# A reordered set-up, and U kept in SBUF as channel tile, rank, batch

## The edit

- Set-up, transfers: affine_w comes in one transfer with other rows on each partition (ScalarE's copy of the turned tiles sorts them), the weight is issued by ScalarE's queue, x of batch 0 goes ahead of the wait for it, x of batch 1 is issued behind chunk 4 and not chunk 2, x of batch 2 once chunk 6 is there, and V, the last column block of W_dec and b_dec are issued later.
- Set-up, TensorE: `make_u(0)`, the first early tile and `make_u(1)` come ahead of the norms, each later `make_u` moves one place forward, and 6 filler products go instead of 12.
- `u_all` is [P, CT, GR, B] and not [P, B, CT, GR], so `product_h` reads its 32 columns at a distance of 16 elements.
- The first step: the product h of batch 3 comes behind the first tile of batch 2. ScalarE makes the high parts one tile at a time, ahead of `x1t`.
- The late output: batch 1's has a buffer of its own (`xt_early[0]`), and `turn_late_z`, `add_late_x`, `add_late` and `rank_late_x` change places.
- The last stores are issued by two queues, two quarters of the partitions each.

ScalarE's old `split_x1`, which `keep_x1` and `split_one` replace, and the new order of its copies in the set-up are cut from the diff.

```diff
         ones = sb("ones", [1, B])
-        u_all = sb("u_all", [P, B, CT, GR])
+        u_all = sb("u_all", [P, CT, GR, B])
...
         late_x1 = slots[2][:, NT, :]
-        late_z = u_rows[:, 0:TB * RUN].rearrange("p (n k) -> p n k", k=RUN)
+        late_z = [u_rows[:, 0:TB * RUN].rearrange("p (n k) -> p n k", k=RUN),
+                  xt_early[0][:, :, :].rearrange("p c s -> p (c s)").rearrange("p (n k) -> p n k", k=RUN)]
...
         w_v = weight.rearrange("(n r) (a k) -> a r n k", r=Q, a=QUADS)
-        affine_v = affine_w.rearrange("(a t j) m -> a j t m", a=QUADS, t=CT)
+        affine_v = affine_w.rearrange("(x p) m -> p x m", p=P)
...
                 step(b, last=b == B - 1)
+
+        def store_half(eng, b, m, some_quads):
+            part = slice(m * TB // 2, (m + 1) * TB // 2)
+            eng.wait_ge(end_step, END_OPS * (m + 2))
+            for a in some_quads:
+                eng.dma_start(out_v[b][a][:, part, :], z_blocks[b % 2][quads[a], part, :])\
+                    .then_inc(out_stored[b % 2], 16)
...
             eng.dma_start(cond_rows[:, :], cond).then_inc(cond_loaded, 16)
-            for a in range(QUADS):
-                eng.dma_start(affine_rows[quads[a], :, :], affine_v[a]).then_inc(affine_loaded, 16)
-            for a in range(QUADS):
-                eng.dma_start(w_blocks[quads[a], :, :], w_v[a]).then_inc(weight_loaded, 16)
-            eng.wait_ge(affine_loaded, 16 * QUADS)
+            eng.dma_start(affine_rows, affine_v).then_inc(affine_loaded, 16)
             load_x(0)
+            eng.wait_ge(weight_loaded, 16 * QUADS)
...
                 load_dec(q)
-                if q == 2:
+                if q == 4:
...
-            for b in range(EARLY, EARLY + 4):
+            eng.wait_ge(dec_loaded[(CHUNKS - 2) % DEC_BUFS][MT - 1], 16 * ((CHUNKS - 2) // DEC_BUFS + 1))
+            load_x(EARLY)
+            eng.wait_ge(xt_turned, CT * 2)
+            load_x(EARLY + 1)
+            for b in range(EARLY + 2, EARLY + 4):
...
                 for a in range(QUADS):
-                    eng.dma_start(out_v[e][a], late_z[quads[a], :, :]).then_inc(late_stored, 16)
+                    eng.dma_start(out_v[e][a], late_z[e][quads[a], :, :]).then_inc(late_stored, 16)
...
                 if last:
-                    for n in range(2):
-                        part = slice(n * TB // 2, (n + 1) * TB // 2)
-                        eng.wait_ge(end_step, END_OPS * (n + 2))
-                        for a in range(QUADS):
-                            eng.dma_start(out_v[b][a][:, part, :], z_blocks[b % 2][quads[a], part, :])\
-                                .then_inc(out_stored[b % 2], 16)
+                    for m in range(2):
+                        store_half(eng, b, m, (0, 1))
...
         def _(eng):
+            for a in range(QUADS):
+                eng.dma_start(w_blocks[quads[a], :, :], w_v[a]).then_inc(weight_loaded, 16)
...
                           bias.rearrange("(a c j) -> c a j", a=QUADS, c=CT)).then_inc(cols_loaded, 16)
-            eng.wait_ge(v_zeroed, 1)
-            for g in range(4):
-                eng.dma_start(v_raw[g * GR:g * GR + K, :], v_mat).then_inc(v_loaded, 16)
-            eng.wait_ge(bdec_zeroed, 1)
-            for g in range(4):
-                eng.dma_start(bdec_last[:, g, 0:K], b_dec[C * K:(C + 1) * K].rearrange("(a k) -> a k", a=1))\
-                    .then_inc(bdec_last_loaded, 16)
...
             eng.activation(cols[:, :], h_ps[:, MT * B:MT * B + 2 * CT], ACT.Identity).then_inc(small_kept, 1)
-            eng.dma_start(dec_last[:, :, :], dec_v[:, :, C * K:(C + 1) * K]).then_inc(last_loaded, 16)
-            for a in range(QUADS):
-                eng.dma_start(bdec_col[quads[a], :, :], bdec_v[a]).then_inc(bdec_loaded, 16)
...
                 eng.wait_ge(affine_turned, m + 1)
-                eng.activation(affine_t[:, m, :], y_ps[m][:, :], ACT.Identity).then_inc(affine_kept, 1)
+                eng.activation(affine_t[:, m, :].rearrange("m (t a j) -> m a t j", t=CT, a=QUADS),
+                               y_ps[m][:, :].rearrange("m (a t j) -> m a t j", t=CT, a=QUADS),
+                               ACT.Identity).then_inc(affine_kept, 1)
+            eng.wait_ge(v_zeroed, 1)
+            for g in range(4):
+                eng.dma_start(v_raw[g * GR:g * GR + K, :], v_mat).then_inc(v_loaded, 16)
+            eng.dma_start(dec_last[:, :, :], dec_v[:, :, C * K:(C + 1) * K]).then_inc(last_loaded, 16)
...
-
...
-            keep_w(0)
-            keep_w(1)
-            square_w(0)
-            keep_w(2)
-            square_w(1)
-            keep_w(3)
-            for c in range(2, CT):
+            for c in range(CT):
+                keep_w(c)
+            split_early_x(0, 0)
+            eng.wait_ge(bdec_zeroed, 1)
+            for g in range(4):
+                eng.dma_start(bdec_last[:, g, 0:K], b_dec[C * K:(C + 1) * K].rearrange("(a k) -> a k", a=1))\
+                    .then_inc(bdec_last_loaded, 16)
+            for c in range(1, CT):
+                split_early_x(0, c)
+            keep_rows(0)
+            for c in range(CT):
                 square_w(c)
-            for c in range(CT):
-                split_early_x(0, c)
+            keep_rows(1)
+            eng.wait_ge(v_ordered, 1)
+            eng.activation(v_stat[:, :], v_perm[:, :], ACT.Identity).then_inc(v_hi_done, 1)
...
             stack_h(EARLY)
-            for c0 in range(0, CT, 2):
-                split_x1(EARLY, c0)
+
+            def keep_x1(b, c0):
+                n = b - EARLY
+                eng.wait_ge(x1_done, CT * n + c0 + 2)
+                if n == 0:
+                    eng.wait_ge(xm_lo_done, CT * b + c0 + 2)
+                if n >= 2:
+                    eng.wait_ge(z_ready, NT * (n - 2) + c0 + 2)
+                eng.activation(x1t[b % 2][:, c0:c0 + 2, :], xt_ps[:, c0:c0 + 2, :], ACT.Identity).then_inc(x1_kept, 2)
+
+            def split_one(b, c):
+                eng.wait_ge(x1_done, CT * (b - EARLY) + c + 1)
+                eng.activation(xm_hi[b % 2][:, c, :], xt_ps[:, c, :], ACT.Identity,
+                               scale=s_tab[:, c, b:b + 1]).then_inc(xm_hi_done, 1)
+
+            for c in range(CT):
+                split_one(EARLY, c)
+            keep_x1(EARLY, 0)
+            keep_x1(EARLY, 2)
...
                 scale_y(b, 0)
+                if b == EARLY:
+                    scale_y(b, 1)
                 if not last:
-                    split_x1(b + 1, 0)
-                    scale_y(b, 1)
-                    split_x1(b + 1, 2)
+                    for c0 in range(0, CT, 2):
+                        keep_x1(b + 1, c0)
+                        split_one(b + 1, c0)
+                        split_one(b + 1, c0 + 1)
+                        if c0 == 0 and b > EARLY:
+                            scale_y(b, 1)
...
                         .then_inc(half_scaled, 1)
+                for m in range(2):
+                    store_half(eng, b, m, (2, 3))
...
+            turn_w(0)
+            turn_w(1)
+            turn_w(2)
+            split_w(0)
+            turn_w(3)
+            split_w(1)
...
                                      ALU.mult, ALU.add).then_inc(s_ready, 1)
-            eng.wait_ge(s_ready, 1)
-            eng.tensor_tensor(style_sq[:, :, :], s_tab[:, :, :], s_tab[:, :, :], ALU.mult).then_inc(s_squared, 1)
-
-            turn_w(0)
-            turn_w(1)
-            split_w(0)
-            turn_w(2)
-            split_w(1)
-            turn_w(3)
+            turn_x(0, 0)
             split_w(2)
-            turn_x(0, 0)
+            turn_x(0, 1)
             split_w(3)
-            for c in range(1, CT):
+            split_early_x(0, 0)
+            for c in range(2, CT):
...
             split_early_x(0, CT - 1)
+            eng.wait_ge(s_ready, 1)
+            eng.tensor_tensor(style_sq[:, :, :], s_tab[:, :, :], s_tab[:, :, :], ALU.mult).then_inc(s_squared, 1)
...
                 eng.tensor_tensor(
-                    u_all[:, :, :, k0:k0 + ranks].rearrange("p b t k -> p k t b"),
+                    u_all[:, :, k0:k0 + ranks, :].rearrange("p t k b -> p k t b"),
...
                     .broadcast_to([P, ranks, CT, B]), ALU.add).then_inc(u_kept, 1)
-            for c in range(CT):
+            stack_h(EARLY)
+            turn_x(EARLY + 1, 0)
+            for c in range(CT):
+                split_x1(EARLY, c)
+            for c in range(1, CT):
                 turn_x(EARLY + 1, c)
-            stack_h(EARLY)
-            for c in range(CT):
-                split_x1(EARLY, c)
...
                 e, t = LATE[i]
-                if t == 0 and e >= 1:
-                    eng.wait_ge(late_stored, 16 * QUADS * e)
                 eng.wait_ge(late_z_ready, i + 1)
-                eng.transpose(late_z[:, :, t * Q:(t + 1) * Q], late_y[e][t].rearrange("p (n r) -> p n r", r=Q))\
+                eng.transpose(late_z[e][:, :, t * Q:(t + 1) * Q], late_y[e][t].rearrange("p (n r) -> p n r", r=Q))\
...
```

(91 more changed lines are left out.)

## What the kernel has to compute

```python
# x: (16, 512, 512), cond: (16, 256), W_dec: (256, 513*30), V: (30, 512)
U = (cond @ W_dec + b_dec).reshape(16, 513, 30)
weight = U[:, :-1, :] @ V                 # a matrix of rank 30 for each batch
x = x + x @ weight + (U[:, -1, :] @ V)[:, None, :]

# weight1: (512, 512), affine_w: (512, 256)
styles = cond @ (affine_w / 16).T + affine_b
ws = weight1[None] * styles[:, None, :]
d = rsqrt(sum(ws * ws, axis=2) + 1e-8)
y = (x * styles[:, None, :]) @ weight1.T * d[:, None, :] + bias
x = x + clip(y, -256, 256)
```

## Baseline

| | before |
|---|---|
| median of 3 runs | 292.87 us (292.63 to 294.88) |
| the profiled execution, its own time | 293.86 us |
| its span | 292.1 us, mean granted clock 0.959 |
| busy: PE / ACT / DVE / POOL | 262.7 / 190.1 / 176.2 / 119.3 us |
| HBM read and written | 34.44 and 16.78 MB |
| DMA queue 1, share of 16 engines | 68.9% |

### Profiler output for the unedited kernel

How to read it: one execution, slowest core, us unless ns; L and a number is a source line. 1 busy time by engine, 2 the same in 40 slices (tenths; PEclk the granted TensorE clock), 3 DMA queues, 4 the chain that set the end, 5 groups by cost and what they waited for, 6 DMA issues and landing times.

```text
span 292.1 us, 4571 instructions
## 1 busy us (share of the span) xinstructions
PE 262.7 (90%) x1627; PEld 196.5 (67%) x1627; DVE 176.2 (60%) x323; ACT 190.1 (65%) x303; POOL 119.3 (41%) x134
## 2 busy tenths in 40 slices
PE   0989999957958999999999999997999999999990
PEld 0885663614735776778787777685878787878880
DVE  0195242101577397959697858859778887662542
ACT  2185345510269798778787879785878788797430
POOL 4100000003000437566675744764657575556640
PEclk9995999985997999999999999999999999999997
DMA  7999999999724607584939390998583915074555
GB/s 167 227 344 384 247 348 360 383 317 217 152 70 75 144 1 162 128 182 108 205 95 221 104 233 17 222 223 186 143 169 111 203 41 144 2 205 99 131 145 144
DMA packets 79915, 51.52 MB, mean 176 GB/s; under 512 B 3468, under 2 KB 79772, under 8 KB 79892
## 3 DMA queue, kind: packets, MB, share of 16 engines
q1 hardware_dynamic: 78816, 50.88, 68.9%
q10 hardware_dynamic: 1076, 0.34, 0.7%
HBM read 34.44 MB, written 16.78 MB: 175 GB/s over the span
## 4 chain that ended last, share of the span: by engine, by line
PE 72%; DMA 8%; DVE 6%; ACT 5%; SPq 3%; issue 2%; POOLq 0%; POOL 0%; ACTq 0%; DVEq 0%
PE y_ps L817 16%; PE y_ps L818 15%; PE y_ps L819 15%; DMA dec<-in_L_cond_W_dec_dram 5%; PE h_ps L765 4%; PE y_ps L757 4%; PE xt_ps L788 4%; PE xt_ps L817 2%; PE xt_ps L819 2%; PE xt_ps L818 2%; DMA y<-in_L_cond_affine_w_dram 2%; PE r_ps L854 2%; DMA out_dram<-u_rows 1%; SPq L251 1%; ACT xm_hi L358 1%
## 5 line engine op out<-in xcount | busy, mean ns | idle before, releaser
L817 PE MATMUL y_ps<-xm_hi,w_hi 128*128 128x512 f32 (+1 forms) x224 | 89.8, 401 | 0.2 <-DVE xm_lo L486 0.2
L818 PE MATMUL y_ps<-xm_lo,w_hi 128*128 128x512 f32 (+1 forms) x224 | 87.9, 393 | 0.0
L819 PE MATMUL y_ps<-xm_hi,w_lo 128*128 128x512 f32 (+1 forms) x224 | 87.3, 390 | 0.0
L697 POOL TENSOR_TENSOR y<-y,x1t 128x512 f32<-128x512 f32 x54 | 69.9, 1294 | 8.0
L486 DVE SCALAR_TENSOR_TENSOR xm_lo<-xt_ps,s_tab,xm_hi 128x512 fp32r<-128x512 f32 x56 | 40.8, 746 | 43.5 <-ACT xm_hi L358 43.5
L368 ACT ACTIVATE y<-y_ps,cols,d_tab 128x512 f32<-128x512 f32 x55 | 42.6, 778 | 36.3 <-PE y_ps L819 34.0
L691 POOL TENSOR_SCALAR y<-y 128x512 f32<-128x512 f32 x54 | 33.1, 614 | 75.1 <-ACT y L368 75.1
L817 PEld LDWEIGHTS y_ps<-xm_hi,w_hi 128*128 128x128 f32 x224 | 42.3, 189 | 12.8 <-ACT y L368 2.5
L819 PEld LDWEIGHTS y_ps<-xm_hi,w_lo 128*128 128x128 f32 x224 | 42.2, 189 | 9.4
L818 PEld LDWEIGHTS y_ps<-xm_lo,w_hi 128*128 128x128 f32 x224 | 42.3, 189 | 8.3
L475 DVE STREAM_TRANSPOSE dec<-x_blocks 128x512 f32<-128x512 f32 x56 | 34.8, 679 | 18.2 <-DMA x_blocks<-in_x_dram 17.9
(11 more groups left out here) (116 smaller groups left out, 259.9 us busy)
## 6 DMA issues: line engine op xcount, KB each, us to landing
x_blocks<-in_x_dram SPq DMA_DIRECT2D x64, 256.0 KB, 4.7
dec<-in_L_cond_W_dec_dram SPq DMA_DIRECT2D x16, 960.0 KB, 11.3
out_dram<-z_blocks SPq DMA_DIRECT2D x52, 256.0 KB, 3.8
out_dram<-u_rows SPq DMA_DIRECT2D x8, 256.0 KB, 4.5
z_blocks<-in_L_cond_weight_dram SPq DMA_DIRECT2D x4, 256.0 KB, 6.0
out_dram<-z_blocks SPq DMA_DIRECT2D x8, 128.0 KB, 2.2
y<-in_L_cond_affine_w_dram SPq DMA_DIRECT2D x4, 128.0 KB, 3.1
z_blocks<-in_L_cond_V_dram ACTq DMA_DIRECT2D x4, 60.0 KB, 3.0
```

The costliest lines, as they stand in the source:

```text
L697: eng.tensor_tensor(y[:, t, :], y[:, t, :], x1t[b % 2][:, t, :], ALU.add).then_inc(z_ready, 1)
L817: eng.matmul(bank[:, cols], w_hi[:, c, out_cols], xm_hi[b % 2][:, c, cols], start=c == 0, stop=False)
L818: eng.matmul(bank[:, cols], w_hi[:, c, out_cols], xm_lo[b % 2][:, c, cols], start=False, stop=False)
L819: last = eng.matmul(bank[:, cols], w_lo[:, c, out_cols], xm_hi[b % 2][:, c, cols], start=False, stop=c == CT - 1)
```

## On the chip

New time over old: 0.9897, so faster.

The changed kernel takes 291.44 us (median of 13 runs, 287.40 to 293.82), the kernel before 292.87 us (13 runs, 291.70 to 294.88). The ratio is 0.9897 with a 95% interval of 0.9858 to 0.9937: about 1% faster, 3.0 us by the ratio, 1.4 us by the medians. The ratio goes over the fast runs alone, those within 1.5% of the fastest of their kernel, and the medians go over all runs.

The account below looks back on a forecast made before the run. Transfers were taken to set the pace until the last slice of W_dec is in. About 5 us (set-up), 1.5, 1.5 and 0.7 sum to 8.7, less 0.8 for new collisions: 7.9 faster, 285.0 us, range 278.5 to 292.0.

Parts of the forecast that it names:

- The first steps: First steps, 72 to 100 us, with 5.7 us of TensorE idle: one product fewer ahead of tile 0 gains 1.5 us.
- The transfers: Set-up: x of batch 2 moved behind the last chunk but one leaves 3.3 us less ahead of chunk 7.
- the 16.01 us of the last transfer: Set-up, chain of waits: TensorE waits from 51.67 us on a 16.01 us transfer of the last chunk.
- The clock: Set-up: with the norms behind chunk 0, TensorE waits less and keeps its clock, an estimated 2 us more.
- The two terms of the set-up: Set-up: 3.3 us from moving x of batch 2 and 2 us from the norms' new place, about 5 us together.
- The second buffer for the late output: Late output: a second buffer removes the wait on its 4.22 us store, taken as 1.5 us.
- The last stores from two queues: End of the kernel: two queues issue the last stores, a gain of 0.7 us.
- The layout: Weight loads of product_h: strided reads cost nothing; opposite case, loads twice as long eat 16 us, time 301 us.

## Review

### Why the prediction missed

The prediction was 285.0 us, faster by 7.9; measured were 291.44 us, faster by 1.4 (3.0 by the ratio). The direction was right and the size wrong. The main cause is the new order of the first step: TensorE makes the rank product of batch 3 behind tiles 1 and 2 of batch 2, ScalarE, which goes through its work in a fixed order, idles 2.97 us for it, and the scaling that would free a bank for the next tile comes late. From the product h of batch 2 to the rank product of batch 4 the changed kernel takes 32.3 us and the one before 26.95: 2.7 us of this are idle time of TensorE, and 2.7 us are the same products at a lower clock (0.84 against 0.94). With the rank product of batch 3 moved ahead of tile 2, and nothing else, the kernel took 286.43 us and the stretch 26.6 us; with all of the first steps as before it took 286.11 us and the stretch 27.6 us. In all five traces that had the product behind tile 2 the stretch took 30.3 to 32.3 us, in the three that had it ahead 26.6 to 27.6. By the ratios to the kernel before, the moved product brought 2.5 us and the old first steps 3.5 us.

- The first steps were forecast to gain 1.5 us, since one product fewer stands ahead of tile 0. This is the step that failed, in sign: they lost 5.4 us. Tile 0 did start early, at 84.22 us instead of 89.54, but the prediction counted only what stood ahead of that tile on TensorE, not what the product moved behind tile 2 holds up on ScalarE. The Trainium skill, page "TensorE: Matmul & The Clock Gate", section "Architectural detail: the array is 16× 32×32, not 1× 128×128", says that the queues of ScalarE and VectorE are strictly first in, first out. The trace agrees: the scaling of tile 2 stands behind copies that can't start before 99.47 us.
- The transfers were forecast to end 3.3 us earlier with x of batch 2 away. This step failed too: they ended at 67.71 us instead of 67.68. The prediction read x of batch 2 as standing ahead of the last chunk of W_dec, chunk 7, but the kernel before already issued it behind that chunk, at 54.38 us, so nothing ahead of the chunk was taken away. The changed kernel issues it at 59.72 us, while the second half of chunk 7 is still on its way, and the two share the engines. The size was near: with x of batch 2 held back until that half had landed, its transfer took 13.34 us instead of 16.40 and chunk 7 came at 63.96 us. But that kernel took 290.20 us, since VectorE writes U only behind its turn of x of batch 2, and the granted clock behind that wait was 0.56 (73 to 80.5 us) instead of 1.00.
- The prediction also read the 16.01 us of the last transfer as time in which TensorE waits. It made early tiles meanwhile and stood idle for 1.61 and 3.41 us of them.
- The clock was forecast to give 2 us more in the set-up. In the changed kernel's trace it is most of the 3.6 us that the set-up gained: from 68 to 72 us it is 1.00 instead of 0.50, the second half of chunk 7's product takes 1.01 us instead of 1.83, and the nine products of the early tile behind it that took 0.43 us each take 0.23, 2.6 us in all. The wait ahead of that half is 3.10 us. This gain is not steady. Four further traces have the same set-up; there the wait is 3.42, 1.15, 3.52 and 3.04 us, the clock from 68 to 72 us is 0.59, 1.00, 0.50 and 0.65, and the product h of batch 2 starts at 79.69, 79.60, 81.55 and 80.62 us instead of 78.73. So the set-up gained 0.8 to 3.6 us, 2.3 on average, against one trace of the kernel before (82.33 us), and that the term of 2 us came out near is in part luck. The two terms of the set-up together were 5 us.
- The second buffer for the late output was forecast to bring 1.5 us. With one buffer the changed kernel took 290.52 us, not told apart from the changed one. The late work did gain 4.2 us between the rank products of batches 4 and 15 (3.5 to 4.2 in the seven traces), 2.7 of them in the two steps from batch 9 to 11, where VectorE had stood 3.27 us for a store, and it did so by its order: the turn now comes when the store is over. The sum missed this, the largest gain of the change. What the second buffer would bring in the old order was not run.
- The last stores from two queues: 0.7 us forecast, 1.1 us shorter from the last rank product to the end; no run undid this alone.
- The layout: no cost forecast, and with the old one the kernel took 290.98 us, not told apart. The reason given was half right: transposes that stream their operand with a stride say nothing of weight loads, which went from 110 to 140 ns and were hidden but for 0.03 us in a product h. The Trainium skill, page "SBUF — State Buffer", section "Door 1: The DMA port swizzle", says that SBUF has lines of 16 bytes and an access that goes to a new line pays a penalty. The longer loads agree with it, at a distance of 64 bytes.

With the one product moved, the kernel comes within 1.5 us of the predicted 285.0 us. That is luck in the sum: the transfers gave nothing of their 3.3 us, and the late work gave 2.7 us more than its term.

### What to carry to other kernels

A product that other engines wait for is placed by what stands behind it in their orders, not by what it delays on its own: an early tile on TensorE was bought with 3 us of idle ScalarE, and the first steps lost 5.4 us, more than the 3.6 us that the set-up gained in the same trace. Before a transfer is counted as moved away, look when it was issued and what was still in flight then. A wait for a store can go by doing the overwriting work later in the step; here a second buffer added nothing to that. A gain read from one trace against another is worth checking in further traces of the same code: the start of one product moved by 2.8 us between five traces with the same set-up.

### What the runs showed of the hardware

Moving two transfers of 2 KB ahead of the weight on the same queue made what waits for the weight start 3.8 us later and the kernel 1.4% slower than the changed one by the ratios (1.0039 against 0.9897), although it removed an 8.1 us wait of TensorE. The weight itself was issued only 0.9 us later; other small transfers came forward too, while it was under way, and which of them held it was not tested alone. A transfer issued behind another on the same queue delayed it: with x of batch 2 issued 8 us before chunk 7 had landed, the last transfer of the chunk took 16.40 us instead of 13.34. The Trainium skill, page "DMA: Bandwidth & Descriptors", section "Two DMAs through the same engine are not ordered", says that descriptors of one queue of one engine start in order but are pipelined, and nothing orders transfers across the 16 engines; so a later transfer is not sure to stay behind. TensorE's granted clock was not the same in traces of the same code: from 68 to 72 us it was 0.50, 0.59, 0.65, 1.00 and 1.00 in five of them.
